# Other steps for the norm transposes, the dense blocks and the rounding in a self attention phase

### What does this kernel compute?

```python
x_norm = _ln(x, norm1_w) * (1 + sc_msa) + sh_msa
t = (h @ qkv_W).reshape(b, n, 3, H, HD)                 # n = 256, H = 16, HD = 32, for each half of x_norm
q, k, v = (t[:, :, 0], t[:, :, 1], t[:, :, 2])
return (_apply_rope(q, cos, sin), _apply_rope(k, cos, sin), v)
...
self_out = _attn(q, k, v, attn_mask[None, None]).reshape(b, s, d) @ attn_out_W
x = x + g_msa * self_out
```

### What was edited?

The norm transposes go two and two into steps 7 and 8 (they were one each in 7 to 10), and behind the projection instead of ahead of it. The last four half blocks of the sample's own queries and keys go from steps 11 to 14 to 9 to 12. The rounding of the norm starts in step 13 instead of 15, the dense blocks of the next sample in step 16 instead of 17, and they leave out steps 19 and 23, where an attend stands. The splits of queries and keys follow.

```diff
 DENSE_NOW = {0: [("value", 2, 0)], 1: [("value", 2, 1)], 2: [("value", 3, 0), ("value", 3, 1)],
              3: [("qk", 4, 0)], 4: [("qk", 4, 1)], 5: [("qk", 5, 0)], 6: [("qk", 5, 1)],
-             11: [("qk", 6, 0)], 12: [("qk", 6, 1)], 13: [("qk", 7, 0)], 14: [("qk", 7, 1)]}
-DENSE_NEXT = {17: [("qk", 0, 0)], 18: [("qk", 0, 1)], 19: [("qk", 1, 0)], 20: [("qk", 1, 1)],
-              21: [("value", 0, 0)], 22: [("value", 0, 1)], 23: [("value", 1, 0)], 25: [("value", 1, 1)],
+             9: [("qk", 6, 0)], 10: [("qk", 6, 1)], 11: [("qk", 7, 0)], 12: [("qk", 7, 1)]}
+DENSE_NEXT = {16: [("qk", 0, 0)], 17: [("qk", 0, 1)], 18: [("qk", 1, 0)], 20: [("qk", 1, 1)],
+              21: [("value", 0, 0)], 22: [("value", 0, 1)], 24: [("value", 1, 0)], 26: [("value", 1, 1)],
               27: [("qk", 2, 0)], 28: [("qk", 2, 1)], 30: [("qk", 3, 0)], 31: [("qk", 3, 1)]}
...
-TURN_AT = (7, 8, 9, 10)
-HIGH_AT, LOW_AT = (15, 15, 16, 16), (16, 16, 17, 17)
-SPLIT_NOW = {0: 2, 1: 3, 8: 4, 9: 5, 14: 6, 16: 7}
-SPLIT_NEXT = {22: 0, 24: 1}
+TURN_AT = (7, 7, 8, 8)
+HIGH_AT, LOW_AT = (13, 13, 14, 14), (14, 14, 15, 15)
+SPLIT_NOW = {0: 2, 1: 3, 7: 4, 8: 5, 13: 6, 15: 7}
+SPLIT_NEXT = {21: 0, 23: 1}
...
-                    if n - 1 in TURN_AT:
-                        norm_out(b + 1, TURN_AT.index(n - 1))
+                    for ch in range(KC):
+                        if TURN_AT[ch] == n - 1:
+                            norm_out(b + 1, ch)
...
-                    norm(b + 1, n)
                     if before and 0 <= n - OUT_AT < 2 * TT:
                         project(b - 1, (n - OUT_AT) // 2, (n - OUT_AT) % 2)
+                    norm(b + 1, n)
...
             def norm(b, n):
-                if n not in TURN_AT:
-                    return
-                ch = TURN_AT.index(n)
-                if ch == 0:
-                    pe.wait_ge(nm.normed.sem, nm.normed.at(b, TT))
-                dense_free(b, "norm", ch)
-                for t in range(TT):
-                    last = pe.transpose(dense[ch % 2][:, t * P:(t + 1) * P], bf["x"][:, t, ch * P:(ch + 1) * P], k.ident[:, :])
-                last.then_inc(norm_mm.sem, 1)
+                for ch in range(KC):
+                    if TURN_AT[ch] != n:
+                        continue
+                    if ch == 0:
+                        pe.wait_ge(nm.normed.sem, nm.normed.at(b, TT))
+                    dense_free(b, "norm", ch)
+                    for t in range(TT):
+                        last = pe.transpose(dense[ch % 2][:, t * P:(t + 1) * P], bf["x"][:, t, ch * P:(ch + 1) * P], k.ident[:, :])
+                    last.then_inc(norm_mm.sem, 1)
```

### Where does the old version spend its time?

The page is one execution under the profiler, slowest core; times in us unless marked ns, Lnnn a source line. Parts: engine busy times, 40 slices in busy tenths (PEclk is TensorE's granted clock), DMA queues, the critical chain, the costliest instruction groups (busy, mean ns, idle before and its releaser), DMA issues. The chain is left out here.

```text
span 2634.7 us, 45332 instructions
## 1 busy us (share of the span) xinstructions
PE 2473.7 (94%) x13712; PEld 1840.5 (70%) x13712; DVE 1592.0 (60%) x4104; ACT 1242.9 (47%) x2684; POOL 1004.7 (38%) x1234
## 2 busy tenths in 40 slices
PE   7889999889999999999998799999899999999997
PEld 4457777566776767767676467776588888888886
DVE  3278788656666667667666387878544434443442
ACT  1155555338787777868777445554331111111110
POOL 0024445345666566666665334444301101110111
PEclk9889999889999999999998999999999999999998
DMA  9511222233233332323333012213231101110110
GB/s 276 156 67 60 80 78 82 91 100 109 65 94 80 87 107 59 109 66 93 80 102 116 21 60 89 81 66 117 99 92 53 52 0 52 52 39 12 52 36 16
DMA packets 129477, 207.43 MB, mean 79 GB/s; under 512 B 39903, under 2 KB 40672, under 8 KB 129264
## 3 DMA queue, kind: packets, MB, share of 16 engines
q1 hardware_dynamic: 118447, 170.58, 22.2%
q0 software_dynamic: 10240, 33.56, 3.4%
q10 hardware_dynamic: 576, 0.79, 0.1%
HBM read 115.87 MB, written 38.65 MB: 59 GB/s over the span
## 5 line engine op out<-in xcount | busy, mean ns | idle before, releaser
L1487 DVE CUSTOM_DVE_ANT_0 s_scores<-s_ps_score,s_mask_add 128x512 f32<-128x512 f32 x512 | 333.8, 686 | 252.7 <-PE s_ps_score L1567 241.9
L1351 POOL TENSOR_SCALAR s_probs<-s_probs,s_inv 128x512 f32<-128x512 f32 x512 | 349.9, 697 | 263.5 <-DVE s_inv L1494 262.4
L1392 ACT ACTIVATE s_probs<-s_scores,s_low_score 128x512 f32<-128x512 f32 x512 | 366.9, 721 | 76.5 <-DVE s_low_score L1487 58.0
L1401 ACT COPY s_probs_t<-s_ps_turn 128x512 f32<-128x512 f32 x512 | 272.4, 583 | 132.4 <-PE s_ps_turn L1577 132.3
L1746 ACT ACTIVATE m_hid<-m_ps_hid,m_b 128x512 f32<-128x512 f32 x128 | 88.3, 690 | 508.2 <-PE m_ps_hid L105 472.2
L867 POOL TENSOR_TENSOR x_probs<-x_probs,x_inv 128x308 f32<-128x308 f32 x256 | 198.4, 778 | 324.4 <-DVE x_inv L975 322.7
L1577 PEld LDWEIGHTS s_ps_turn<-ident,s_probs 128*128 128x128 f32 x2048 | 233.1, 142 | 108.0 <-POOL s_probs L1351 50.3
L1577 PE MATMUL s_ps_turn<-ident,s_probs 128*128 128x128 f32 x2048 | 273.6, 277 | 27.7 <-ACT s_probs_t L1401 24.2
L917 ACT ACTIVATE x_probs<-x_scores 128x308 f32<-128x308 f32 x256 | 118.0, 461 | 330.1 <-DVE x_scores L985 329.7
L1775 DVE CAST m_hh<-m_hid 128x512 fp32r<-128x512 f32 x128 | 57.0, 445 | 358.0 <-ACT m_hid L1746 358.0
L105 PE MATMUL m_ps_hid<-k_xh,k_w 128*128 128x512 f32 x768 | 250.7, 392 | 2.3 <-DVE m_w1l L576 1.2
(11 more groups left out here) (163 smaller groups left out, 5127.3 us busy)
## 6 DMA issues: line engine op xcount, KB each, us to landing
s_stack<-s_high_part SPq DMA_DIRECT2D x504, 64.0 KB, 2.0
x_after_cross<-k_res POOLq DMA_DIRECT2D x64, 256.0 KB, 2.4
norm_x<-x_after_cross SPq DMA_DIRECT2D x16, 1024.0 KB, 7.4
k_res<-x_after_cross SPq DMA_DIRECT2D x16, 1024.0 KB, 6.4
s_stack<-s_with_cos SPq DMA_DIRECT2D x252, 64.0 KB, 2.0
p_w<-L_xcond_adaLN_W SPq DMA_DIRECT2D x9, 1024.0 KB, 14.4
norm_x<-x SPq DMA_DIRECT2D x8, 1024.0 KB, 5.4
k_res<-x SPq DMA_DIRECT2D x8, 1024.0 KB, 5.3
```

The source lines that it names most:

```text
L1351: pool.tensor_scalar(tile, tile, inv[:, n % PR:n % PR + 1], 0.0, ALU.mult, ALU.add).then_inc(probs_done.sem, 1)
L1392: act.activation(probs[:, n % PR, :], scores[:, n % 2, :], ACT.Exp, bias=low_score[:, n % PR:n % PR + 1], scale=-1.0, accum_out=sums[:, n ...
L1401: act.copy(probs_t[:, r, 2 * i:2 * i + 2, :], turn_ps[i][:, :].rearrange("p (c n) -> p c n", c=2)).then_inc(turned_out.sem, 1)
L1487: dve.tensor_tensor_reduce(scores[:, n % 2, :], score_ps[n % 2][:, :], mask_add[:, 2 * half + n % 2, :], 1.0, BIG, ALU.add, ALU.min, low_s ...
```

### What were the times without the change?

| what | value |
| --- | --- |
| median of 3 runs | 2638.81 us (2637.01 to 2641.58) |
| the profiled execution's own time | 2636.35 us |
| its span | 2634.7 us |
| TensorE busy | 2473.7 us (94%) |
| VectorE busy | 1592.0 us (60%) |
| ScalarE busy | 1242.9 us (47%) |
| GpSimd busy | 1004.7 us (38%) |
| first and last score matmul | 563.3 and 1463.6 us |
| 925 to 1037 us, 112 us, TensorE / ScalarE / VectorE / GpSimd busy | 108.39 / 87.76 / 75.86 / 72.03 us |
| granted clock in that stretch | 1.00 |

### What did the forecast say?

TensorE was taken to bound steps holding more than scores and transposes, ScalarE bare ones. +1.0 us for each of six loop samples and about 2 for the last make +8, less 2 for the first: 2645 us, between 2633 and 2655.

### Did it help?

Change in run time: +1.9%.

The changed kernel took 2686.43 us (median of 4 runs, 2685.46 to 2690.26) against 2637.91 us for the kernel before: a ratio of 1.0189, 95% interval 1.0167 to 1.0211. It is 48.5 us slower. The two profiled executions took 2636.35 and 2690.26 us, the latter being the longest of its four.

The account below looks back on a forecast made before the run.

Parts of the forecast that it names:

- In steps 13 to 15 about 4.7 us of wait in place of 3.4, a loss of 1.3 per sample.: Bare steps 13 and 14, each with rounding on ScalarE, ahead of step 15's attend: TensorE waits 4.7 us, not 3.4; loss 1.3.
- Only 25 and 29 are bare in the last quarter, as 19 and 23 hold an attend, which covers ScalarE: a gain of 1.3.: Steps 24 to 31: fewer bare steps, so TensorE's wait for ScalarE falls from 2.5 to about 1.2 us; gain 1.3.
- The first old half block in step 9 waits 1.0 us for its bank.: Step 9: the half block needs the bank ScalarE empties of the third norm chunk, read 1.05 us later; loss 1.0.
- The first sample may give back 2 us.: First sample: 2 us taken off the forecast's +8 us for what it may give back.
- The last costs 2: Last sample, without next blocks: a half block moved out of two steps into projection steps costs about 2 us more.
- +1.0 us per sample: Sum of the gain in the last quarter and the losses before step 15's attend and in step 9, for six loop samples.

### Why was the prediction wrong?

It forecast 2645 us, slower by 7, and 2686.4 us was measured, outside its range. The direction was right, the size was not.

The main cause of the 48.5 us is that the old half blocks were taken out of steps 13 and 14. TensorE then has only scores and transposes in the two steps ahead of an attend, waits there for ScalarE's copies of the probabilities, and runs the attend behind these waits at half clock. With the norm transposes alone moved the kernel took 2645.9 us, and with the old blocks and their splits moved as well 2679.7, which is 34 of the 48.5 us; the early rounding and the other places of the next sample's blocks add the last 7. With one of the two pairs of half blocks put back into 13 and 14 the kernel took 2647.9 us, so moving the last pair is worth about 30 us. With that pair in place the clock held, and a VectorE subtraction that had stretched to 1.64 us in step 13 took 0.69 again; the 30 us are the price of both together.

The points of the prediction:

- "In steps 13 to 15 about 4.7 us of wait in place of 3.4, a loss of 1.3 per sample." This is the step that failed most. Its mechanism was right: two ScalarE steps of 3.4 us against 1.34 us of TensorE, and an attend that can't hide them. The wait was about right too: the trace shows 2.05 and 2.34 us, 4.4 together. But the loss in steps 13 to 18 is 4.3 us per sample, as the wait was priced at its own length and the clock behind it was left out. Behind these waits the granted clock was 0.51 for 5.1 us, the attend took 3.64 us instead of 1.93, and the transposes 1.80 instead of 1.09, together 2.4 us in the sample read. With six more matmuls in each of steps 14 and 15 of the six samples in the loop, in time that was idle, the kernel took 2673.6 us, 13 us less than without them, and the attends took 1.93 us. The Trainium skill, page "TensorE: Matmul & The Clock Gate", section "What's actually happening", says that the throttled clock is the default and that activity releases it; by that rule, which this trace bears out, idle time on the engine that bounds a phase can cost more than its own length.
- "Only 25 and 29 are bare in the last quarter, as 19 and 23 hold an attend, which covers ScalarE: a gain of 1.3." This step failed too. An attend needs the copy of the step before it, so it waits first and covers nothing of that wait. The attends of 19 and 23, bare after the change, waited 0.59 and 1.31 us, where they waited for nothing before, and steps 19 to 31 lost 0.7 us per sample where a gain of 1.3 was forecast.
- "The first old half block in step 9 waits 1.0 us for its bank." Right in mechanism, and near in size: 1.04 us in the trace, a loss of 1.3 in steps 7 to 12. With the half block issued behind the projection that step was 1.3 us shorter, 9 us in seven samples, and the kernel took 2673.7 us, about 13 less; the difference came where the clock fell less, which the forecast had no term for.
- "The first sample may give back 2 us." It lost 7.7. It has no projection to put between the paired transposes, and its steps 7 to 12 grew by 5.0; with the transposes alone moved it was already 5.1 us longer, and the kernel 6.8 (2645.9 against 2639.1). Its steps 13 to 18 grew by 3.3 as in the loop. "The last costs 2": it is 7.7 us longer in the trace, with attends of 3.6 us in steps 15, 23 and 27. The prediction works neither of these two terms out from rows.
- Not foreseen at all: moving a split (VectorE's making of the high and low parts of queries and keys) into the step in which GpSimd adds the rope parts. VectorE's subtraction of two tensors took 1.64 us there instead of 0.69. In the kernel with transposes and old blocks moved, the split one step later gave 20 us or more (2657.4 instead of 2679.7). In the changed kernel the same edit gave nothing (2686.0 us), as ScalarE, with its rounding, is late there anyway; with the rounding spread as well it was 2667.6 us, and with the rounding spread alone 2685.4. The two causes hide each other.

So for the size: +1.0 us per sample was forecast for the loop, and 6.1 were measured on the mean (5.3 to 6.5). The gains of the runs don't add up to 48.5 us, and need not. The half clock, 13 us or somewhat more by the run with added matmuls, is a consequence of the waits, so that one edit that shortens them gains both.

What stays open is how much of the wait of 1.31 us in step 23 is due to the stretched subtraction of step 21, and what putting a pair of half blocks back would give with the rounding early, as in the changed kernel. Neither was tried.

### What carries over to other kernels?

Steps with little work for the bounding engine are a buffer for what others must do in them; before filler is moved out, sum the other engines' work up to the next point that needs their result, here the attend, which waits for the copy just before it. An idle microsecond on TensorE is to be priced with what follows it: look for a stretch of the same kernel where it waited as long, and read the granted clock there. The kernel before had such a stretch in its last sample, in TensorE's timeline: transposes that waited 2.15 us ran at half clock (1.94 us instead of 1.06 to 1.09), and so did the attend behind them (the granted clock was 0.56 from 1425 to 1433 us).

```profile
1422.65 1.94 PE L1577 MATMUL s_ps_turn<-ident,s_probs 128*128 128x128 f32 x8 [2.15 <-ACT s_probs_t L1401]
...
1428.73 3.54 PE L1588 MATMUL s_ps_att<-s_probs_t,s_vals 128*32 128x256 f32 x32 [0.73 <-ACT s_probs_t L1401]
```

When a table moves, check every pair of engines that now meet in one step, and if removing one cause gives nothing, remove two together before ruling either out.

### What did the runs show of the hardware?

- The clock is a matter of small differences. Waits of 1.01, 0.30 and 1.47 us within steps 14 and 15 were followed by an attend of 3.64 us, waits of 1.01 and 1.23 us in the same steps by one of 1.93 us, and the kernels differ by 20 us. The work ahead of them was alike. The waits alone do not settle it: with the rounding spread and the split later, waits of 1.52 and 1.75 us came before an attend of 1.93 us in one sample and before one of 3.30 us in another. So a single sample is not enough to price such a wait.
- More work can be faster: 72 matmuls whose results nobody reads took 13 us off.
- VectorE's subtraction with two SBUF inputs took 1.64 to 1.67 us in all 23 cases of the changed kernel where it began beside GpSimd's addition, 0.98 to 1.06 where it began beside GpSimd's multiplication (in the kernel before, and in two with the split moved), and 0.69 alone. GpSimd's addition took 1.33 to 1.35 us beside it; in the kernel before it takes 1.26 to 1.34 us in all cases but one. The Trainium skill, "GPSIMD Engine Reference", section "Specifications", states that GpSimd's SBUF interfaces are shared with VectorE, with contention where VectorE's instruction has two SBUF inputs; this trace agrees.
